# The Newton step and mean product of the tokens' normalisation, moved from VectorE to GpSimd

### What does this kernel compute?

```python
def _layernorm(x, axis=-1, eps=1e-05):
    m = jnp.mean(x, axis=axis, keepdims=True)
    v = jnp.var(x, axis=axis, keepdims=True)
    return (x - m) / jnp.sqrt(v + eps)
...
x = L0_attn_x                                   # [4, 1024, 128] float32
x = x + _layernorm(attention(_layernorm(x)))    # 16 heads of 64, relative position bias, softmax, Wo, bo
x = x + _layernorm(fourier_layer(_layernorm(x)))
```

### Which lines change?

The Newton step leaves VectorE's `s` slot. A new function for GpSimd computes it, with seven operations in place of four, in a slot `a` after nine of the sixteen low halves of a period. It takes place in the period in which the job began, where it stood one period later before.

```diff
--- before.py
+++ after.py
@@ -63,8 +63,8 @@
 TOKENS = 2 * (B - 1)
 JOBS = {slot: (1 + slot // 2, slot % 2) for slot in range(TOKENS)}
 JOB = {slot: place for place, slot in enumerate(JOBS)}
-USED = {'s': {slot + d for slot in JOBS for d in (0, 1)}, 'n': {slot + d for slot in JOBS for d in (0, 1)},
-        'x': {slot + 2 for slot in range(TOKENS)}, 'z': set(), 'a': set()}
+USED = {'s': set(JOBS), 'n': {slot + d for slot in JOBS for d in (0, 1)},
+        'x': {slot + 2 for slot in range(TOKENS)}, 'z': set(), 'a': set(JOBS)}
 BEGIN = {'q': 4, 'v': 2, 'T': 2, 'W': 1, 'Q': 1, 'K': 1}
 
 
@@ -203,7 +203,7 @@
         sd, rs, nm = stat[:, 256:256 + BLOCKS], stat[:, 288:288 + BLOCKS], stat[:, 320:320 + BLOCKS]
         jst = [lst[:, i, 0:24].rearrange("p (g c) -> p g c", c=6) for i in range(2)]
         jmv = [lst[:, i, 24:32].rearrange("p (g c) -> p g c", c=2) for i in range(2)]
-        jrs, jnm, jt = ([lst[:, i, 32 + 4 * k:36 + 4 * k] for i in range(2)] for k in range(3))
+        jrs, jnm, jt, jve, jh = ([lst[:, i, 32 + 4 * k:36 + 4 * k] for i in range(2)] for k in range(5))
 
         x0a_in, x0b_in, x1_in, x2_in, x3_in = (sem(s) for s in ("x0a_in", "x0b_in", "x1_in", "x2_in", "x3_in"))
         rel_in, oh_in, far_src, id_in, w0_in, w_in = (sem(s) for s in ("rel_in", "oh_in", "far_src", "id_in", "w0_in", "w_in"))
@@ -219,7 +219,7 @@
         zeroed, ones_done = sem("zeroed"), sem("ones_done")
         far_step, far_pool, far_act, far_out = (sem(s) for s in ("far_step", "far_pool", "far_act", "far_out"))
         spread_done, ln_done, guess_done = (sem(s) for s in ("spread_done", "ln_done", "guess_done"))
-        eps_ready, newton, scale_done, norm_done = sem("eps_ready"), sem("newton"), sem("scale_done"), sem("norm_done")
+        eps_ready, mean_done, newton, scale_done, norm_done = sem("eps_ready"), sem("mean_done"), sem("newton"), sem("scale_done"), sem("norm_done")
         toep_in, near_in = [sem(f"toep_in{i}") for i in range(3)], [sem(f"near_in{i}") for i in range(2)]
         q_in, k_in, mrow_in = sem("q_in"), sem("k_in"), sem("mrow_in")
         low_in = [sem(f"low_in{i}") for i in range(2)]
@@ -810,6 +810,24 @@
                                         PP[:, u % 2, j, 0, :], ALU.subtract).then_inc(lo_done, 1)
 
 
+            def pool_scale(pool, slot):
+                job = JOB[slot]
+                i = job % 2
+                pool.wait_ge(guess_done, job + 1)
+                wait(pool, norm_done, job - 1)
+                nc.gpsimd.tensor_scalar(jve[i], jmv[i][:, :, 1], EPS, -0.5, ALU.add, ALU.mult).then_inc(newton, 1)
+                nc.gpsimd.tensor_tensor(jh[i], jrs[i], jrs[i], ALU.mult).then_inc(newton, 1)
+                pool.wait_ge(newton, 5 * job + 2)
+                nc.gpsimd.tensor_tensor(jh[i], jh[i], jve[i], ALU.mult).then_inc(newton, 1)
+                pool.wait_ge(newton, 5 * job + 3)
+                nc.gpsimd.tensor_scalar(jh[i], jh[i], 1.5, None, ALU.add).then_inc(newton, 1)
+                pool.wait_ge(newton, 5 * job + 4)
+                nc.gpsimd.tensor_tensor(jrs[i], jrs[i], jh[i], ALU.mult).then_inc(newton, 1)
+                pool.wait_ge(newton, 5 * job + 5)
+                nc.gpsimd.tensor_tensor(jve[i], jmv[i][:, :, 0], jrs[i], ALU.mult).then_inc(mean_done, 1)
+                pool.wait_ge(mean_done, job + 1)
+                nc.gpsimd.tensor_scalar(jnm[i], jve[i], -1.0, None, ALU.mult).then_inc(scale_done, 1)
+
             def dve_rowmax(dve, a):
                 u, tile = a // NT, a % NT
                 if tile == 0:
@@ -885,18 +903,6 @@
                     nc.vector.tensor_tensor(part, aux[:, :], part, ALU.add).then_inc(aux_free, 1)
 
             def dve_norm(dve, slot):
-                if slot - 1 in JOBS:
-                    job = JOB[slot - 1]
-                    i = job % 2
-                    dve.wait_ge(guess_done, job + 1)
-                    nc.vector.scalar_tensor_tensor(out=jt[i], in0=jrs[i], scalar=-0.5, in1=jrs[i], op0=ALU.mult, op1=ALU.mult).then_inc(newton, 1)
-                    dve.wait_ge(newton, 3 * job + 1)
-                    nc.vector.scalar_tensor_tensor(out=jt[i], in0=jmv[i][:, :, 1], scalar=EPS, in1=jt[i], op0=ALU.add, op1=ALU.mult).then_inc(newton, 1)
-                    dve.wait_ge(newton, 3 * job + 2)
-                    nc.vector.scalar_tensor_tensor(out=jrs[i], in0=jt[i], scalar=1.5, in1=jrs[i], op0=ALU.add, op1=ALU.mult).then_inc(newton, 1)
-                    dve.wait_ge(newton, 3 * job + 3)
-                    nc.vector.scalar_tensor_tensor(out=jnm[i], in0=jmv[i][:, :, 0], scalar=-1.0, in1=jrs[i],
-                                                   op0=ALU.mult, op1=ALU.mult).then_inc(scale_done, 1)
                 if slot in JOBS:
                     b, half = JOBS[slot]
                     job = JOB[slot]
@@ -984,7 +990,10 @@
             def _(pool):
                 pool_first(pool)
                 for what, index in turns(POOL_ORDER, POOL_FIRST):
-                    pool_low(pool, index)
+                    if what == 'L':
+                        pool_low(pool, index)
+                    else:
+                        pool_scale(pool, index)
                 pool_tail(pool)
 
             @block.vector
```

### What does the profiler show before the change?

One profiled execution on the slowest core, in us unless ns is written; L12 is line 12 of the kernel. 1 busy time (PEld: TensorE's weight loads), 2 busy tenths in 40 slices (PEclk: granted clock), 3 DMA queues, 4 the chain that ended last, 5 costly groups with the idle time before them and its releaser, 6 DMA issues.

```text
span 1396.9 us, 42294 instructions
## 1 busy us (share of the span) xinstructions
PE 1285.2 (92%) x17554; PEld 830.1 (59%) x17554; DVE 1185.1 (85%) x2992; ACT 1186.6 (85%) x1426; POOL 1123.3 (80%) x546
## 2 busy tenths in 40 slices
PE   4779888988999999999999999999999999999834
PEld 2246555655666666666666666666666666666634
DVE  6788899889888898888888888888888888888285
ACT  6679777977999999999999999999999999998554
POOL 7487667766988889888889888889888889888722
PEclk8799999999999999999999999999999999999977
DMA  6632133213333222223333333222223333330202
GB/s 189 170 88 64 25 88 88 62 28 88 88 88 88 76 74 72 69 64 88 88 88 88 88 88 88 70 78 69 65 74 88 88 88 88 88 88 2 62 1 61
DMA packets 66655, 109.63 MB, mean 78 GB/s; under 512 B 10944, under 2 KB 29376, under 8 KB 66464
## 3 DMA queue, kind: packets, MB, share of 16 engines
q1 hardware_dynamic: 65824, 106.08, 28.5%
q10 hardware_dynamic: 640, 0.86, 0.3%
HBM read 53.06 MB, written 3.24 MB: 40 GB/s over the span
## 4 chain that ended last, share of the span: by engine, by line
PE 82%; DVE 6%; issue 5%; POOL 3%; ACT 2%; SPq 2%; DMA 1%; POOLq 0%; DVEq 0%; ACTq 0%
PE st L654 20%; PE pre L654 10%; PE pv L669 10%; PE pv L671 9%; PE pv L670 8%; PE st L636 6%; PE aux L694 6%; PE aux L724 4%; PE pre L636 3%; PE aux L705 3%; PE aux L715 2%; POOL PP L809 2%; DVE lst L894 1%; DVE lst L896 1%; DVE st L833 1%
## 5 line engine op out<-in xcount | busy, mean ns | idle before, releaser
L809 POOL TENSOR_TENSOR PP<-P,PP 128x1024 f16<-128x1024 f32 x512 | 1076.9, 2135 | 213.7 <-ACT PP L759 212.5
L759 ACT ACTIVATE PP<-P 128x1024 f16<-128x1024 f32 x512 | 524.7, 1053 | 1.0
L669 PEld LDWEIGHTS pv<-V,PP 128*128 128x128 f16 x4096 | 381.5, 99 | 99.5 <-issue 68.3
L669 PE MATMUL pv<-V,PP 128*128 128x65 f16 x4096 | 424.3, 194 | 5.9 <-POOL PP L809 4.4
L821 DVE CUSTOM_DVE_ANT_0 st<-st,toep 128x1024 f32<-128x1024 f32 x342 | 421.9, 1247 | 7.7 <-issue 7.7
L670 PE MATMUL pv<-V,PP 128*128 128x64 f16 x4096 | 422.9, 194 | 0.0
L671 PE MATMUL pv<-V,PP 128*128 128x65 f16 x4096 | 421.7, 196 | 0.0
L670 PEld LDWEIGHTS pv<-V,PP 128*128 128x128 f16 x4096 | 383.6, 97 | 26.2 <-issue 1.7
L742 ACT ACTIVATE P<-st 128x1024 f32<-128x1024 f32 x341 | 346.0, 1023 | 52.9 <-DVE st L833 48.8
L671 PEld LDWEIGHTS pv<-V,PP 128*128 128x128 f16 x4096 | 383.8, 98 | 0.0
L654 PE MATMUL st<-q,k 128*128 128x512 f16 x1364 | 347.0, 384 | 26.3 <-DVE mcol L821 24.4
(11 more groups left out here) (137 smaller groups left out, 1382.4 us busy)
## 6 DMA issues: line engine op xcount, KB each, us to landing
toep<-brow_d SPq DMA_DIRECT2D x64, 480.0 KB, 4.6
q<-hiT SPq DMA_DIRECT2D x128, 128.0 KB, 2.4
k<-hiT SPq DMA_DIRECT2D x124, 128.0 KB, 2.3
near<-erow_d SPq DMA_DIRECT2D x64, 154.0 KB, 4.4
q<-loT SPq DMA_DIRECT2D x64, 128.0 KB, 2.4
k<-loT SPq DMA_DIRECT2D x64, 128.0 KB, 2.4
k<-far_d SPq DMA_DIRECT2D x62, 64.0 KB, 2.0
out<-ys SPq DMA_DIRECT2D x4, 512.0 KB, 3.2
```

Of the source, the lines that this page charges most:

```text
L669: nc.tensor.matmul(acc, PP[:, u % 2, j, 0, part], v[:, DH:2 * DH + 1], start=(j == 0), stop=False)
L759: nc.scalar.activation(PP[:, u % 2, j, 0, :], P32[:, a % RING, :], ACT.Copy).then_inc(ph_done, 1)
L809: nc.gpsimd.tensor_tensor(PP[:, u % 2, j, 1, :], P32[:, a % RING, :], PP[:, u % 2, j, 0, :], ALU.subtract).then_inc(lo_done, 1)
```

### How long did it take before?

| | before |
|---|---|
| median of 3 runs | 1397.25 us |
| the profiled execution's own time | 1398.73 us |
| its span in the trace | 1396.9 us |
| mean granted TensorE clock | 0.961 |
| PE busy | 1285.2 us (92%) |
| DVE busy | 1185.1 us (85%) |
| ACT busy | 1186.6 us (85%) |
| POOL busy | 1123.3 us (80%) |
| chain that ended last | PE 82%, DVE 6%, issue 5%, POOL 3%, ACT 2% |

### Did it help?

Faster: a run takes 3.3% less time than it did.

The kernel after took 1351.52 us (median of four runs, 1350.21 to 1352.61), beside 1397.67 us for the kernel before on the same chip: a ratio of 0.9669, 95% interval 0.9652 to 0.9686. That is 46.1 us less. The profiled spans differ by 47.1 us (1396.9 and 1349.8).

A forecast was written before the change was run, and what follows sets the result against it. TensorE was taken to set the pace; of 8.0 us extra in each of six Newton-step periods about 1.3 us stays, so 6 x 6.7 = 40 us comes off 1397.25 us, giving 1357 us, range 1350 to 1370 us.

The forecast's parts named there:

- The operations each wait out one of GpSimd's: VectorE's four 128x4 operations, 7.0 us in a row, look like each waiting out a GpSimd low half of 2.1 us.
- TensorE stands still for these 7 us, and its clock falls: VectorE's row maxima and band additions free the score banks; TensorE stands still during the 7.0 us, clock at 0.93.
- What stays costs 1.3 us a period: VectorE's statistics, 1.2 us, ScalarE's normalisation, 37.07 against 35.65 us busy, and four transposes keep about 1.3 of 8.0 us.
- upper bound of 6 x 8.0 = 48 us: Six periods with a Newton step take 46.8 us against a steady 38.8 us; at most 48 us hangs on them.
- Seven operations on GpSimd cost 2 to 3 us a period and fit: Seven small operations added on GpSimd, 7 x 0.3 us plus gaps, fit where it is busy about 34.3 of 38.8 us.
- ScalarE's guess: Input GpSimd's added operations wait for; it comes earlier in ScalarE's order than the high half before them, so no new wait.
- The strongest way to slower: Seven GpSimd operations take some 2.1 us each, setting a 49.0 us period: 1410 us; chance of slower by over 0.2% 0.03.

### Why was the prediction right?

The change took the kernel from 1397.67 to 1351.52 us. The main cause: four chained operations on 128x4 values held VectorE for 7.1 us in each of six periods while GpSimd ran its low halves (the subtractions on 128x1024 values, L809), and for that time no row maximum of VectorE freed one of the three PSUM banks that TensorE writes scores into. With them gone a period with a job (the normalisation of half a batch item) takes 38.8 us and not 46.8 us. Two runs show the two halves of this. With the same arithmetic left on VectorE in one-input form it took 2.4 us and the kernel 1360.6 us. With the change made and 6.27 us of unrelated statistics operations put in the old place the kernel took 1393.9 us again.

The prediction forecast 1357 us within 1350 to 1370 us. Its direction and mechanism were right; the measured time lies near the lower end of the range, as one term of the sum was too large. Point by point:

- *The operations each wait out one of GpSimd's.* The trace of the kernel before shows it by where they end. The second one ran from 94.16 to 96.22 us, beside this low half, which ended at 96.20:

```profile
94.06 2.14 POOL L809 TENSOR_TENSOR PP<-P,PP 128x1024 f16<-128x1024 f32 x1
```

In all six periods each of the four ended 0.02 us after a low half did. With the same arithmetic at the same place in operations that read one tensor from SBUF, each took 0.20 to 0.21 us. The counterpart is at the start of the kernel before: with GpSimd only writing constants, a two-input operation of the same kind, on 128x8 values, took 0.17 us:

```profile
8.46 4.01 POOL L308 MEMSET k<- 1x1024 f16 x4
...
9.20 0.17 DVE L430 SCALAR_TENSOR_TENSOR stat<-stat 128x8 f32<-128x8 f32 x1 [0.25 <-ACT stat L383]
...
9.61 0.17 DVE L434 SCALAR_TENSOR_TENSOR stat<-stat 128x8 f32<-128x8 f32 x1
```

The Trainium skill, page "SBUF — State Buffer", section "Who interferes with whom", says that a VectorE instruction with two SBUF inputs contends with a GpSimd instruction that reads SBUF and not with one that only writes, and that one with a single SBUF input outside the two-port modes does not contend. This case agrees: 2.06 us beside GpSimd's subtractions, 0.17 us beside its writing of constants, and 0.21 us for the operations on one column, which read one tensor and a scalar per partition.

- *TensorE stands still for these 7 us, and its clock falls.* Before, TensorE waited up to 6.4 us at a time for the row maximum, not quite the 7 us, and later: VectorE was held from 93.3 to 100.4 us, TensorE stood from 96.9 to 103.2. The granted clock of such a period was 0.93, a mixture of 2.4 and 1.2 GHz; after, that wait is gone and the clock is 1.00. Of the 8.0 us that the period was longer, 5.8 us are TensorE standing still (6.37 us idle against 0.53) and 2.2 us are the same matmuls taking longer (40.43 us busy against 38.27). With three of the four two-input operations kept and the fourth in one-input form, 5.6 us in all, the kernel took 1387.7 us: the time follows the length of the hold. From 2.4 to 5.6 us of hold six periods gave 27.1 us more, 1.4 us for each us of hold. The period with 5.6 us had a clock of 0.96 and the one with 2.4 us 1.00. The first is 4.2 us longer (44.5 against 40.3 us): 2.5 us of standing still and 1.7 us of longer matmuls (40.06 us busy against 38.34). The lower clock is thus enough to account for the 1.0 us by which the period grew more than the hold; no run changed the clock alone.

- *What stays costs 1.3 us a period.* This is the term that was mis-sized. Statistics, normalisation and transposes were to keep 1.3 of the 8.0 us, so that the gain was put at 6 x 6.7 = 40 us. The period with a job took 38.8 us, as long as a steady one: VectorE was busy 34.82 us and ScalarE 36.91 us in it, both below 38.8, and the remainder was hidden entirely. The prediction had VectorE at 34.5 of 38.8 us in its own figures, which already left room for it. The gain was 46.1 us, close to the upper bound of 6 x 8.0 = 48 us that the prediction gave first.

- *Seven operations on GpSimd cost 2 to 3 us a period and fit.* They took 1.95 us with their gaps, 0.20 to 0.23 us each, just under the estimate, and did not wait for ScalarE's guess. They fit, but not with 4.5 us to spare: with seven more of them, 1.9 us, the kernel took 1359.2 us, 7.7 us longer, as ScalarE waited for low halves before its exponentials. The prediction counted 34.3 of 38.8 us as busy and took the other 4.5 us for free. It is not all free: some of GpSimd's idle time stands between a low half and the high half of ScalarE that it waits for (2.04 us before one low half), and ScalarE waits for low halves in turn.

- *The strongest way to slower*, GpSimd's small operations waiting 2.1 us each for VectorE, did not occur; none took longer than 0.24 us.

Left open in part: with three of the operations kept on VectorE and the mean product given to GpSimd in the middle of the next period, the kernel took 1405.8 us, more than with all four on VectorE. The trace shows ScalarE waiting up to 3.9 us per period for GpSimd, whose slot came late. With the same three kept and the fourth on VectorE in one-input form, so with no such hand-over, it took 1387.7 us. So the 18 us between them go with the hand-over and the place of its slot; the two were not told apart.

### What carries over to other kernels?

A tiny operation that lasts as long as a big one of another engine may be waiting for it. Look for a duration that equals the neighbour's and for ends that coincide. Here a chain of four cost the rest of the low half under way and then three whole ones. Before moving the work, try a form with one SBUF tensor: here that alone gave 37.6 of the 46.1 us. When work moves to an engine between its large operations, do not take the span less its busy time as free room; doubling the moved work shows how near the edge it is. And where the remaining work of a period fits under the pace of its slowest engine, as VectorE's 34.8 of 38.8 us did, do not charge it again.

### What did the hardware show that was not expected?

- A single two-input operation among GpSimd's back-to-back low halves took 0.85 us and cost the kernel nothing that could be measured (1350.9 us with one of them back on VectorE, 1351.5 without). It waited for the rest of a low half only: five of six began 1.30 us into one and took 0.85 us, the sixth began 1.18 us into one and took 0.98. The second in a chain took 2.06 us in all six periods within 7 ns, the third and fourth 2.04 to 2.05 us, each up to the end of the next low half of 2.135 us.
- The price of VectorE's holds is not in proportion to their length. In each of six periods 0.85 us cost nothing, 2.4 us cost 1.5 us, 5.6 us cost 6.0 and 7.1 us cost 7.7. Between 2.4 and 5.6 us that is 1.4 us for each us of hold, as the granted clock of such a period goes from 1.00 to 0.96.
